# A transformer layer on eight cores: the wait of every stage on the stage before it is left out, and only the listed dependences stay

## The edit

The flag that adds the last stage to every wait list is set to false. Some marks are added to lists: the clearing of the history buffers waits for the matmuls that read the modulation row, which shares a buffer with one of them; the layer norm's statistics wait for the last use of their scratch, and its output for the last readers of `y_blk`. After the sum of squares of a chunk's output, the mark handed on is that of the last of five steps (mE), not of the first (mA).

```diff
-SERIAL = True
+SERIAL = False
...
-        m_hist0 = st("vector", DVE, [], [
+        m_hist0 = st("vector", DVE, [gt_mm, gar_mm], [
...
+            "ln_free": m_gates,
...
-            stats0 = st("vector", DVE, [state["m_x"]], [
+            stats0 = st("vector", DVE, [state["m_x"], state["ln_free"]], [
...
-            apply = st("scalar", ACT, [rst], [
+            apply = st("scalar", ACT, [rst, state["y_free"]], [
...
+            last_tmm = None
             for gp in range(4):
...
+                last_tmm = tmm
             state["pstr_free"] = m_prev
             state["m_h"] = m_prev
+            state["y_free"] = last_tmm
+            state["ln_free"] = apply
...
                 mix_marks = [mE]
-                mix_marks = [mA]
                 state["m_mix_done"] = mix_marks[-1]
```

## The program it belongs to

```python
h = layernorm(x) * (1 + ca) + sa
x = x + ga * attn(h)
h = layernorm(x) * (1 + cb) + sb
x = x + gb * tanh(((h @ weight) @ aux_weight1) @ aux_weight2 + bias)

# attn: 4 heads of 256
q, k, v = (silu(causal_dwconv(h @ W, conv)) for W, conv in (...))   # 4 taps
beta, w_global, p = sigmoid(h @ Wb), sigmoid(h @ Wg + bg), softmax(logits / temp)
# delta rule over chunks, q and k l2-normed, v and k scaled by beta:
T = inv(eye + tril(k_beta @ k.T, -1)); u = T @ v; w = T @ k_beta
u_i = u_i - w_i @ S
o_i = q_i @ S + tril(q_i @ k_i.T) @ u_i
S = S + k_i.T @ u_i
# local part: v, a 3-tap and a 31-tap causal filter of v, mixed by p
o = w_global * o + (1 - w_global) * local_mix
return rmsnorm(o) @ Wo
```

## Baseline

| | |
|---|---|
| time, median of 3 runs | 3889.66 us (3884.18 to 3891.59) |
| profiled execution, its own time | 3884.8 us |
| span of the slowest core (core 5) | 3882.9 us |
| busy: PE, weight loads, DVE, ACT, POOL | 35%, 14%, 27%, 10%, 2% |
| granted TensorE clock, mean of core 5 | 0.632 |
| chain that ended last | PE 36%, DVE 27%, DMA 18%, ACT 10%, issue 8% |

### Its profile

The page is one execution under the profiler, slowest core; times in us unless marked ns, Lnnn a source line. Parts: engine busy times, 40 slices in busy tenths (PEclk is TensorE's granted clock), DMA queues, the critical chain, the costliest instruction groups (busy, mean ns, idle before and its releaser), DMA issues.

```text
span 3882.9 us, 16126 instructions; the slowest of 8 cores (3866.3 to 3882.9 us)
## 1 busy us (share of the span) xinstructions
PE 1372.9 (35%) x5208; PEld 555.9 (14%) x5208; DVE 1047.1 (27%) x1904; ACT 391.8 (10%) x527; POOL 70.0 (2%) x136
## 2 busy tenths in 40 slices
PE   0222324333343333333343333333343333334343
PEld 0001001222111001222111111122211110122111
DVE  0002233444201123444201113444301112444400
ACT  0001111000111101000101101000101111000110
POOL 0000000000000000000000000000000000000000
PEclk9999665555665665555565665555575666555566
DMA  4331110000111110000021110000021110000022
GB/s 127 57 60 22 27 22 0 0 1 0 22 32 44 32 22 0 0 0 0 11 38 44 27 32 0 0 0 0 6 38 44 27 27 11 0 0 0 0 38 49
DMA packets 24821, 83.89 MB, mean 22 GB/s; under 512 B 3548, under 2 KB 3967, under 8 KB 24614
## 3 DMA queue, kind: packets, MB, share of 16 engines
q0 software_dynamic: 18800, 65.13, 10.2%
q1 hardware_dynamic: 5942, 17.74, 1.3%
HBM read 139.60 MB, written 8.39 MB: 38 GB/s over the span
## 4 chain that ended last, share of the span: by engine, by line
PE 36%; DVE 27%; DMA 18%; ACT 10%; issue 8%; DVEq 0%; ACTq 0%; SPq 0%; POOLq 0%; POOL 0%
DVE y_blk L554 5%; PE ps_p L524 4%; PE ps_p L1058 4%; DMA w_str<-wf_a 4%; DMA z_blk<-wmod 4%; PE ps_q L1058 3%; PE ps_q L524 3%; PE ps_o L1025 2%; DMA w_str<-wf_w 2%; DMA w_str<-wq 2%; DMA w_str<-wv 2%; DMA w_str<-wk 2%; DVE Rt L865 2%; DVE Pp L849 2%; PE ps_o L595 2%
## 5 line engine op out<-in xcount | busy, mean ns | idle before, releaser
L524 PE MATMUL ps_p<-h_blk,w_str 128*128 128x512 bf16 x384 | 171.1, 625 | 515.5 <-DMA w_str<-wk 206.4
L1077 DVE TENSOR_SCALAR y_blk<-y_blk,gates_fm 128x512 bf16<-128x512 bf16 x32 | 11.3, 353 | 731.9 <-ACT y_blk L1073 731.9
L554 DVE SCALAR_TENSOR_TENSOR y_blk<-z_blk,convw_sb,y_blk 128x512 bf16<-128x512 bf16 x288 | 194.0, 745 | 3.8
L524 PE MATMUL ps_q<-h_blk,w_str 128*128 128x512 bf16 x384 | 127.3, 490 | 42.8 <-ACT z_blk L534 42.8
L524 PEld LDWEIGHTS ps_p<-h_blk,w_str 128*128 128x128 bf16 x384 | 49.3, 137 | 624.4 <-issue 624.4
L857 PE MATMUL ps_g<-Rt,Pp 128*128 128x128 bf16 x384 | 56.2, 300 | 138.3 <-DVE Qp L852 123.2
L1025 PE MATMUL ps_o<-wo_sb,ss_tm 128*128 128x512 bf16 x256 | 92.3, 539 | 21.7 <-ACT ss_tm L1021 21.7
L849 DVE CAST Pp<-ps_p 128x512 bf16<-128x512 f32 x96 | 66.4, 691 | 115.0 <-PE ps_q L841 101.6
L1058 PE MATMUL ps_p<-kh_blk,w_str 128*128 128x512 bf16 x128 | 56.6, 620 | 114.4 <-DMA w_str<-wf_a 114.4
L498 PE MATMUL ps_tr<-eye_sb,y_blk 128*128 128x128 bf16 x256 | 32.4, 306 | 177.7 <-ACT y_blk L489 136.8
L1058 PE MATMUL ps_p<-h_blk,w_str 128*128 128x512 bf16 x128 | 56.2, 617 | 109.6 <-DMA w_str<-wf_w 109.6
(11 more groups left out here) (222 smaller groups left out, 2347.8 us busy)
## 6 DMA issues: line engine op xcount, KB each, us to landing
w_str<-wf_a POOLq DMA_DIRECT2D x32, 512.0 KB, 5.1
z_blk<-wmod POOLq DMA_DIRECT2D x32, 384.0 KB, 4.4
x_tm<-x SPq DMA_DIRECT2D x1, 8192.0 KB, 29.3
w_str<-wq POOLq DMA_DIRECT2D x16, 512.0 KB, 5.0
w_str<-wk POOLq DMA_DIRECT2D x16, 512.0 KB, 5.0
w_str<-wv POOLq DMA_DIRECT2D x16, 512.0 KB, 5.0
w_str<-wf_w POOLq DMA_DIRECT2D x16, 512.0 KB, 5.0
out<-x_tm SPq DMA_DIRECT2D x4, 2048.0 KB, 6.6
```

The costliest lines, as they stand in the source:

```text
L524: (lambda e, g=g, m=mc, pp=pp: e.matmul(pp[:, 0:512], w_str[:, 256 * g + 128 * (m % 2): 256 * g + 128 * (m % 2) + 128], h_blk[:, 512 * g:5 ...
L554: (lambda e, g=g, j=j: e.scalar_tensor_tensor(y_blk[:, 512 * g:512 * (g + 1)], z_blk[:, 516 * g + j + 1: 516 * g + j + 513], convw_sb[:, c ...
```

## Timing with the edit

Run time went down by 16.4%.

| | before | after |
|---|---|---|
| time, median | 3888.93 us | 3249.85 us (3246.77 to 3251.24, 8 runs) |
| ratio | | 0.8357, 95% interval 0.8348 to 0.8366 |
| profiled execution, its own time | 3884.8 us | 3247.7 us |
| span of the slowest core | 3882.9 us (core 5) | 3246.2 us (core 6) |

The account below looks back on a forecast made before the run. One chain of waits through all five engines was taken to set the time, no engine busy over 35%. Terms 4 x (64 + 30 + 13 + 22) + 21 + 88 = 625 us, taken as 600, gave 3,290 us, range 3,150 to 3,420.

Parts of the forecast that it names:

- Copies beside the matmuls: Weight pairs: the 0.88 us between groups and most of 1.2 us before the next issue go, about 1.9 us a pair.
- the gate multiply: Weight pairs: 8 us more gained where this multiply was on the chain, within 64 us a block.
- the feared way to a slower kernel: All matmuls at clock 0.5, 363 us more, and 128 streamed loads each 2 us longer: about 3,900 us; slower 0.02.
- Convolutions under the next projection: Q's and K's convolutions run under the next projection; third matmul group stalls some 9 us; 15 us gained twice, 30 a block.
- two loads that go out a stage early: Streamed weights: 10 us gained for two loads issued a stage early, within 64 us a block.
- Chunks: Each 92 us chunk is a PE-DVE chain by data and loses only about 5.5 us, 22 us a block.
- Gates and l2 norms: Rest of a block: the norms' ping-pong and gates gain about 13 us a block.
- The store's wait: Block ends: the wait for the output store goes in three of four blocks, 7 us each.
- The setup: Input load runs beside the others, first modulation load near 50 us, not 83.97; about 88 us gained with small steps.
- The 32 modulation loads: Setup: these loads go from 6.52 us to about 4.95 us each, 50 us gained.
- The small steps: Setup: minor steps that bring the 34 + 50 us gain to about 88 us.
- its last step: End of the sum: 625 us of gain taken as 600, for copies and loads that collide.

## Review

### Why the prediction was right, and where its sum was off

**Main cause.** The change takes one wait out of each stage: that on the stage written just before, on whatever engine. Copies, convolutions and loads now run beside the matmuls. With the added marks alone and the waits kept, the kernel took 3,891.7 us; with the waits gone, 3,249.9 us. With them gone in the three projections and three dense layers only, 3,506.6 us: 60% of the gain lies where weights are streamed, and was forecast at 94 us a block; the traces show 95. VectorE and ScalarE are busy for as long as before. TensorE is busy for less, on the six cores with a full record 1,283 us where it was 1,368 us, as some matmuls became shorter and the ends of neighbouring groups overlap. What part of this shortened the span outside the streamed layers is not shown.

**Copies beside the matmuls.** A pair is one weight load and the two groups of eight matmuls that use it. The forecast was that within a pair the pause before the second group and most of the delay of the next load go, and that the load stays exposed since there is one weight buffer. The traces show it: the time from load to load fell from 13.67 to 11.91 us in the projections and from 14.29 to 11.74 us in the dense layers (loads that go out a stage early, or are held up by the SiLU, left out), with 5.3 us from issue to the first matmul before and 5.4 us after. With the copies alone put back on the chain the kernel took 3,440.0 us, 190 us more or 48 a block. By the forecast's terms, 1.9 us a pair and 8 us a block for the gate multiply, the pairs put back are an estimate of 46 to 50 us, so that size was close. A later, smaller one (155 to 170 us in all for that put-back) left out that the second group also runs slower behind a pause, an estimate of 20 us from the means over eight cores; the rest of that miss is open. Where the granted clock reads 0.5 (the 1.2 GHz level), the matmuls of a group start 0.43 us apart; where it reads 1.0 (2.4 GHz), 0.22 us apart. Most groups right behind a wait for a load take 3.57 us, at the lower level throughout. A second group takes 1.89 to 3.57 us with a pause before it, and 1.89 to 3.20 us without. The granted clock in the first block's dense layers (columns: window, length, busy of PE and count, weight loads, DVE, ACT, POOL, clock, DMA share, GB/s), before:

```profile
1024.00:1193.00 169.00, 74.09 (x192) 22.45 (x192) 2.47 (x7) 16.11 (x25) 6.34 (x12) 0.66 0.22 37
```

and after:

```profile
844.00:977.00 133.00, 66.50 (x186) 23.51 (x188) 2.47 (x7) 15.82 (x25) 5.81 (x11) 0.73 0.26 44
```

So the feared way to a slower kernel, that all matmuls fall to a granted clock of 0.5, did not come: it rose from 0.66 to 0.73 here, and from 0.632 to 0.651 over the slowest core's span. Over the dense layers of all cores and blocks it went from 0.674 to 0.719, and with the copies put back it was 0.667.

**Convolutions under the next projection.** Forecast: 30 us a block, since K and V still stall some 9 us where their copies stand behind the SiLU. Measured: with the next projection's first load put back behind the SiLU the kernel took 3,384.2 us, 134 us more, or 34 a block. If this and the 190 us of the copies add, 57 of the 381 us are left, 14 a block; the forecast had 10 for two loads that go out a stage early. No run put these back, nor the copies of K's and V's first pair. The stall is there: K's third matmul group waits 12.97 us, of which about 7 us lie behind the landing of its weights (issued at 320.58 us, 5.4 us until a first matmul, and the group starts at 332.95 us). The chain in it is convolution, 1.28 us of loading the SiLU table, 3.62 us of SiLU, copy. The Trainium skill, page "ScalarE: Activation LUTs", section "What ACT_TABLE_LOAD costs", gives about 1,283 ns for such a load, and the trace agrees with 1.28 us; the 1,380 ns of drain that it adds are not seen here, where SiLU starts 0.02 us behind the load. ACT had been idle for 19.28 us before that load.

**The rest of a block.** Chunks were sized at 5.5 us each and gave 5.8 (92 us over sixteen). Three of TensorE's longest waits in them, which end on VectorE, hardly moved (138.3, 170.7 and 199.2 us in all before, 138.7, 171.4 and 194.4 after), as a chain by data would have it; what the 5.8 us are made of was not tested. Gates and l2 norms, together with the small steps of the layer norms, were sized at 13 us a block; the first two alone gave 15.4. Here the gates' matmuls had stood 96.8 us in all behind V's SiLU, and now follow V's projection with no wait. The store's wait was sized at 7 us in three blocks and gave 20 us in all.

**The setup** was mis-sized: 88 us forecast, 78 measured. The first modulation load went out at 53.25 us in place of 83.97, so 31 us sooner and not 34. The 32 modulation loads were forecast to go from 6.52 to 4.95 us apart, by the first two of them; those did come to 4.93 us, but the means of all are 6.79 and 5.27 us, which gives 47 us and not 50. The small steps, 4 us of the forecast, gave next to nothing. The loads ahead of the modulation loads also took longer: the output weights 18.89 us where it had been 15.99, beside the loads of constants, and the gate weights 9.47 us where it had been 2.15, beside the input load.

**Where the sum was off** is its last step. The terms summed to 625 us, and 25 us were taken off for copies and loads that collide, which gave 3,290 us. Loads did collide in the setup, as just said, but not in the blocks: the streamed loads land in 5.1 to 5.2 us, as against 5.0 to 5.1 before, and the streamed layers, the chunks and the gates came out above their terms. The sum left alone would have given 3,264 us; the time was 3,250 us. That it comes so near is in part luck: the setup gave 10 us less than its term, and the rest of the sum some 22 us more.

**What bounds it now.** Of the 11.7 to 11.9 us between two loads TensorE waits 5.4 us and more for the load. The Trainium skill, page "Trainium Kernel Development and Optimization", section "Best Practices", asks to "Double-buffer for performance: Overlap DMA with compute"; here the trace shows what one buffer costs, and no run here shows two.

### What to carry to other kernels

Where no engine is busy for much of the span (here 35% at most), write down for each stage which of its waits are for data or a buffer and which only for order; what the second kind is worth is read stage by stage, by laying the next stage's first work beside the last one's and going on to the next shared buffer. Here such a sum held, term by term, within a tenth or so (94 forecast and 95 measured a block for the streamed weights, 88 and 78 in all for the setup); a discount for contention that no row shows is a guess. A wait taken away exposes the next one: here the single weight buffer, and copies that stand behind a long SiLU in the order of their engine.

### What the runs showed of the hardware

A small load beside a large one pays for it. The gate weights, 40 KB, landed in 2.10 to 2.15 us in the three kernels that load them alone, and in 6.84 to 9.47 us in the three where the 8 MB input load runs on another queue at the time; the input load itself took 28.2 to 29.3 us in the first three and 30.2 to 32.1 us in the others. And in the dense layers matmuls gain where a pause before them is left out: over all eight cores the mean of the second groups was 478 to 497 ns in three kernels with the pause and 462 to 465 ns in three without, at a granted clock of 0.66 to 0.67 and of 0.72. In the projections the gain is less sure: 461 to 477 ns with the pause, 456 to 460 ns without.
